# A quarter of a graph kernel's edges gathered on TensorE in four hops, the adjacency build moved to hop 0, and layer norms drawn ahead of the item rows

**Profile.** The page is one execution under the profiler, slowest core; times in us unless marked ns, Lnnn a source line. Parts: engine busy times, 40 slices in busy tenths (PEclk is TensorE's granted clock), DMA queues, the critical chain, the costliest instruction groups (busy, mean ns, idle before and its releaser), DMA issues.

```text
span 6845.6 us, 96638 instructions
## 1 busy us (share of the span) xinstructions
PE 4376.4 (64%) x19868; PEld 3750.0 (55%) x19869; DVE 3891.7 (57%) x8767; ACT 421.2 (6%) x1401; POOL 4169.3 (61%) x4109
## 2 busy tenths in 40 slices
PE   2754554634778888866666645666654666664899
PEld 1443453523668888865555544555544555553899
DVE  5764655777866666636666635666644666654211
ACT  0111111110000000000000000000000000001100
POOL 1477775731037777767777776777776777774000
PEclk9655555556975555555555555555555555555999
DMA  1344465423642222222222222222222222232576
GB/s 40 104 140 122 143 152 125 145 64 94 178 112 75 74 75 75 75 56 74 75 75 75 75 58 73 74 75 74 75 66 66 74 75 74 75 73 79 187 271 233
DMA packets 540070, 671.65 MB, mean 98 GB/s; under 512 B 102862, under 2 KB 425131, under 8 KB 529996
## 3 DMA queue, kind: packets, MB, share of 16 engines
q0 software_dynamic: 143584, 320.73, 17.7%
q1 hardware_dynamic: 393026, 345.94, 16.5%
q10 hardware_dynamic: 3418, 4.48, 0.2%
HBM read 511.17 MB, written 160.80 MB: 98 GB/s over the span
## 4 chain that ended last, share of the span: by engine, by line
POOL 46%; issue 32%; PE 10%; DVE 6%; DMA 4%; SPq 1%; ACT 1%; POOLq 0%; DVEq 0%; ACTq 0%; PEldq 0%; PEld 0%
POOL U L675 45%; PE ps L1093 6%; DMA U<-edge_fe 2%; PE ps L880 1%; DVE U L1500 1%; DVE U L1472 1%; SPq L545 1%; DVE U L1197 1%; DVE U L1113 1%; PE ps L956 1%; SPq L582 0%; DMA U<-tab_he,stage 0%; DVE U L1284 0%; DMA tab_f<-U 0%; PE ps L1058 0%
## 5 line engine op out<-in xcount | busy, mean ns | idle before, releaser
L675 POOL DMA_INDIRECT U<-tab_f,stage x3224 | 3239.1, 1005 | 1353.0 <-issue 979.9
L880 PE MATMUL ps<-U 128*125 128x128 f32 x8160 | 2131.7, 419 | 1280.2 <-DVE U L1197 1279.5
L880 PEld LDWEIGHTS ps<-U 128*125 128x125 f32 x8160 | 1731.5, 301 | 1491.3 <-issue 1491.2
L1137 DVE TENSOR_TENSOR U<-dloc,iota_p 128x500 f32<-128x500 f32 x1225 | 839.7, 686 | 1623.8 <-DMA U<-tab_f,stage 1566.0
L675 POOL DMA_INDIRECT U<-tab_he,stage x806 | 854.0, 1060 | 475.1 <-issue 239.8
L868 PE MATMUL ps<-gap 128*128 128x125 f32 x2816 | 828.3, 448 | 117.2 <-DVE gap L1160 64.9
L868 PEld LDWEIGHTS ps<-gap 128*128 128x128 f32 x2816 | 661.9, 325 | 276.6 <-DVE gap L1160 273.3
L1197 DVE TENSOR_TENSOR U<-U,ex_it 128x512 f32<-128x512 f32 x1020 | 705.4, 692 | 0.0
L981 PE MATMUL ps<-U 125*128 x1632 | 421.5, 440 | 218.4 <-ACT U L775 218.4
L877 PEld LDWEIGHTS ps<-w_it,U 128*125 128x125 f32 x1632 | 435.3, 327 | 221.2 <-issue 221.2
L1172 DVE SCALAR_TENSOR_TENSOR gap<-gap,U,ps 128x125 f32<-128x125 f32 x1408 | 483.3, 343 | 109.0 <-DVE gap L1172 18.4
(11 more groups left out here) (241 smaller groups left out, 2450.2 us busy)
## 6 DMA issues: line engine op xcount, KB each, us to landing
adj<-gap SPq DMA_DIRECT2D x1408, 64.0 KB
edge_fe<-U SPq DMA_DIRECT2D x204, 256.0 KB, 2.5
U<-edge_fe SPq DMA_DIRECT2D x204, 256.0 KB, 3.0
U<-tab_f,stage POOLq DMA_INDIRECT x3224
ex_it<-adj SPq DMA_DIRECT2D x30, 1600.0 KB, 6.2
U<-adj SPq DMA_DIRECT2D x30, 1600.0 KB, 6.1
fe_a<-adj SPq DMA_DIRECT2D x15, 1600.0 KB, 6.1
U<-tab_he,stage POOLq DMA_INDIRECT x806
```

The costliest lines, as they stand in the source:

```text
L675: pool.indirect_dma_start(to[:, k, j, :], None, table, bass.IndirectOffsetOnAxis(ap=stage[:, k, j:j + 1], axis=0)).then_inc(got[k], 16)
L880: mm = nc.tensor.matmul(ps[0:BN, bass.ds(b * F, F)], hot[:, k, j, :], ga[:, k, j, :], start=False, stop=False, skip_group_check=True)
L1137: return v.tensor_tensor(to[:, (k + ahead) % SLOTS], dloc[:, bass.ds(item_of(r, k, ahead), G)].unsqueeze(2).to_broadcast([P, G, BN]), iota ...
```

**Timings so far.**

| what | value |
| --- | --- |
| median of 3 executions | 6847.19 us |
| profiled execution, its own time | 6847.41 us |
| its span | 6845.6 us |
| mean granted TensorE clock, share of full speed | 0.577 |
| PE / PEld busy | 4376.4 us (64%) / 3750.0 us (55%) |
| DVE busy | 3891.7 us (57%) |
| ACT busy | 421.2 us (6%) |
| POOL busy | 4169.3 us (61%) |
| chain that ended last | POOL 46%, issue 32%, PE 10%, DVE 6%, DMA 4% |

**Task.**

```python
h = relu(layernorm(x))
# layer 0: attention over the edges, then five hops
hn = layer_norm(h) * g1 + b1
fh, ft, fe = (hn @ W.T for W in (W_head, W_tail, W_ent))      # 8 heads of 16
e = sum_over_head(leaky_relu(fh[src] * ft[dst]) * attn) * log(deg)[dst] / 16
a = segment_softmax(e, dst)
f = fe
for _ in range(5):
    f = 0.85 * segment_sum(f[src] * a, dst) + 0.15 * fe
rst = f + h
x = x + rst + relu(layer_norm2(rst) @ W_ff1.T + b_ff1) @ W_ff2.T + b_ff2
# layer 1: three graph convolutions with D^-1/2 (A + I) D^-1/2, A[dst, src] = sum of edge_weight
h = relu(layernorm(x))
x = x + conv2(relu(conv1(relu(conv0(h)))))
```

**Change tried.** In hops 1 to 4 POOL gathers 12 of each 16 items, 612 a hop in 153 groups ("P"). The edges of the other 204 items are sorted again, into at most 500 items (125 groups, "E"), each of one cell: one target bucket and one pair of neighbouring source buckets. For such an item DVE makes two one-hots of the sources, TensorE multiplies them with the rows of the hop before, which lie in SBUF, into bank 7, DVE multiplies bank 7 with the shares, ACT makes the one-hot of the targets, and TensorE sums. A fixed string interleaves E and P groups. Ranks and positions for the second sort are worked out in the scoring stage, POOL scatters the payload in hop 0. The build of the adjacency goes to hop 0: 352 batches of four window items, two after each message group; a batch is one PSUM bank, into which TensorE also adds what the batch before carries over, and ACT copies it out. The one-hots of odd batches are ACT's. The weighted degrees are summed in the scoring stage. At the beginning the layer norms and the first transposes stand ahead of the conversion of the item rows, and the projections go in seven steps over two halves of PSUM.

```diff
+PC = 12
+PR = CHUNKS - PC
+PE_IN = PR * CI
+GATHER_ITEMS = PC * CI
+SUP = 2 * BN
+SB = -(-N_NODES // SUP)
+LAST_SUP = N_NODES - SUP
+CELLS = NB * SB
+EG = 125
+KI = EG * G
+EGB = -(-KI // P)
+PAY = HEADS + 1
+PGROUPS = GATHER_ITEMS // G
+PQ = PC // G
+HOP_ITERS, EPI, PPI = 12, 10, 12
+E_TAIL, P_TAIL = EG - HOP_ITERS * EPI, PGROUPS - HOP_ITERS * PPI
+UNITS, TAIL_UNITS = "EPEPEPPEPEPEPEPPEPEPEP", "EPPEPPEPPEPPEP"
+SRC_RING, P_RING = 5, 6
+P_AHEAD = 4
...
-BG = 2
-BUILD_HOPS = HOPS - 1
...
+            def store_windows(r, i):
+                _, to = nc.values_load_multi_w_load_instructions(
+                    target[0:1, bass.ds(r * (BPI * BG) + i * BG, BG)], engines=(sp.engine,), min_val=0,
+                    max_val=WINDOWS + WIN_SPARE - 1, skip_runtime_bounds_check_because="a window or a spare row after them")
+                sp.wait_ge(acc_ready, r * BPI + (i + 2))
+                for j in range(BG):
+                    sp.dma_start(adj[:, bass.ds(to[j], 1), :].rearrange("p w c -> p (w c)"),
+                                 win_acc[:, i % 2, j, :]).then_inc(acc_out[i % 2], 16)
...
+            src_groups = src_row_d[0:KI].rearrange("(e g) n -> e (g n)", g=G)
+            for n in range(1, HOPS):
+                with sp.Fori(0, EG // SRC_RING) as r:
+                    for k in range(SRC_RING):
+                        sp.wait_ge(hs_ready, r * (2 * SRC_RING) + 2 * (e_before(n) + k + 1))
+                        sp.dma_start(src_rows[:, k, :], src_groups[bass.ds(r * SRC_RING + k, 1), :].to_broadcast([BN, G * P])
+                                     ).then_inc(loaded[k], 16)
...
+            for i in range(PE_IN):
+                pool.indirect_dma_start(pay_d, bass.IndirectOffsetOnAxis(ap=pay_at[:, i:i + 1], axis=0),
+                                        pays[2 * i // PE_IN][:, i % (PE_IN // 2), :], None).then_inc(pay_moved, 16)
...
+                with pool.Fori(0, HOP_ITERS) as r:
+                    for i in range(PPI):
+                        gather_rows(s, r, i)
+                for i in range(P_TAIL):
+                    gather_rows(s, HOP_ITERS, i)
...
+            def hot_dst(s, r, i):
+                act.wait_ge(e_done, r * EPI + (e_before(s) + i + 1))
+                for j in range(G):
+                    nc.scalar.activation(hot[:, 2 + i % 2, j, :], iota_bn, ACT.Square, scale=-1.0,
+                                         bias=dst_s[:, bass.ds(r * (EPI * G) + (i * G + j), 1)]).then_inc(hd_link, 1)
+                act.wait_ge(hd_link, r * (EPI * G) + G * (ODD + e_before(s) + i + 1))
+                nc.scalar.activation(hot[:, 2 + i % 2].rearrange("p g n -> p (g n)"),
+                                     hot[:, 2 + i % 2].rearrange("p g n -> p (g n)"), ACT.Relu, scale=-1.0,
+                                     bias=1.0).then_inc(hd_ready, 1)
...
+            def odd_hot(r, i):
+                act.wait_ge(batch_done, r * BPI + (i + 1))
+                for j in range(BG):
+                    nc.scalar.activation(hot_p[:, 1, j, :], iota_p[:], ACT.Square, scale=-1.0,
+                                         bias=win_p[:, bass.ds(r * (BPI * BG) + (i * BG + j), 1)]).then_inc(hd_link, 1)
+                act.wait_ge(hd_link, r * (BPI // 2 * BG) + BG * (i // 2 + 1))
+                nc.scalar.activation(hot_p[:, 1].rearrange("p g n -> p (g n)"), hot_p[:, 1].rearrange("p g n -> p (g n)"),
+                                     ACT.Relu, scale=-1.0, bias=1.0).then_inc(odd_hots, 1)
+            with act.Fori(0, BUILD_ITERS) as r:
+                for i in range(BPI):
+                    if i % 2 == 0:
+                        odd_hot(r, i + 1)
+                    act.wait_ge(batch_done, r * BPI + (i + 3))
+                    act.wait_ge(acc_out[i % 2], r * (16 * BG * BPI // 2) + 16 * BG * (i // 2 + 1))
+                    nc.scalar.copy(win_acc[:, i % 2, :, 0:CELL], ps[:, 7 * BANK:7 * BANK + BG * CELL].rearrange(
+                        "p (j n) -> p j n", n=CELL)).then_inc(acc_ready, 1)
...
-            def sum_groups(s, r0, r1, building):
+            def first_hop(r0, r1, building):
                 with pe.Fori(r0, r1) as r:
                     for k in range(SLOTS):
-                        if building:
-                            pe.wait_ge(prod_ready, r * SLOTS + (steps_before(s) + k + 1))
-                            pe.wait_ge(acc_ready, r * SLOTS + (steps_before(s) + k + 1))
-                            for j in range(BG):
-                                mm = nc.tensor.matmul(ps[:, 7 * BANK + j * CELL:7 * BANK + (j + 1) * CELL],
-                                                      hot_p[:, k % 2, j, :], prod[:, k % 2, j, :],
-                                                      start=True, stop=True)
-                            mm.then_inc(cell_sums, 1)
                         buckets = buckets_of(pe, item_of(r, k))
-                        pe.wait_ge(msgs_ready, r * (2 * SLOTS) + (msgs_before(s) + 2 * (k + 1)))
+                        pe.wait_ge(msgs_ready, r * (2 * SLOTS) + (GROUPS + 1 + 2 * (k + 1)))
                         for j, b in enumerate(buckets):
-                            if s == 1:
-                                nc.tensor.matmul(ps[0:BN, bass.ds(b + W_SUMS, 1)], hot[:, k, j, :],
-                                                 w_it[:, bass.ds(r * PER_ITER + (k * G + j), 1)],
-                                                 start=False, stop=False, skip_group_check=True)
                             mm = nc.tensor.matmul(ps[0:BN, bass.ds(b * F, F)], hot[:, k, j, :], ga[:, k, j, :],
                                                   start=False, stop=False, skip_group_check=True)
                         mm.then_inc(groups_done, 1)
+                        if building:
+                            for i in (2 * k, 2 * k + 1):
+                                window_batch(r, i)
+            def window_batch(r, i):
+                _, at = nc.values_load_multi_w_load_instructions(
+                    slot_at.bitcast(I32)[0:1, bass.ds(r * (BPI * BG) + i * BG, BG)], engines=(pe.engine,), min_val=0,
+                    max_val=(BG - 1) * CELL, skip_runtime_bounds_check_because="a window at most one on from the item before")
+                _, (carry_,) = nc.values_load_multi_w_load_instructions(
+                    carry_at[:].bitcast(I32)[0:1, bass.ds(r * BPI + i, 1)], engines=(pe.engine,), min_val=0,
+                    max_val=2 * BG * ROW, skip_runtime_bounds_check_because="a row of the two halves or the zero row")
+                pe.wait_ge(acc_ready, r * BPI + (i + 1))
+                clear((7,))
+                nc.tensor.matmul(bank(7, CELL), ident[:], carry_from[:, bass.ds(carry_, CELL)],
+                                 start=False, stop=False, skip_group_check=True)
+                pe.wait_ge(batch_ready, r * (BPI // 2 * (2 * BG + 1)) + (i + 1) * BG + i // 2 + 1)
+                if i % 2:
+                    pe.wait_ge(odd_hots, r * (BPI // 2) + (i // 2 + 1))
+                for j, to in enumerate(at):
+                    mm = nc.tensor.matmul(ps[:, bass.ds(to + 7 * BANK, CELL)], hot_p[:, i % 2, j, :], prod[:, i % 2, j, :],
+                                          start=False, stop=False, skip_group_check=True)
+                mm.then_inc(batch_done, 1)
+            def gather_group(s, r, i):
+                _, bases = nc.values_load_multi_w_load_instructions(
+                    cell_base[0:1, bass.ds(r * (EPI * G) + i * G, G)], engines=(pe.engine,), min_val=0, max_val=NB - 2,
+                    skip_runtime_bounds_check_because="the lower of two neighbouring buckets")
+                pe.wait_ge(hs_ready, r * (2 * EPI) + 2 * (e_before(s) + SRC_RING + i + 1))
+                pe.wait_ge(e_msgs, r * EPI + (e_before(s) + i + 1))
+                for j, b in enumerate(bases):
+                    for c in range(2):
+                        mm = nc.tensor.matmul(bank(7)[:, j * F:(j + 1) * F], hot_s[:, i % 2, c, j, :],
+                                              na[0:BN, bass.ds(b + c, 1), :].rearrange("p b f -> p (b f)"),
+                                              start=(c == 0), stop=(c == 1))
+                mm.then_inc(gathered, 1)
+            def sum_group(s, r, i):
+                _, buckets = nc.values_load_multi_w_load_instructions(
+                    cell_bucket[0:1, bass.ds(r * (EPI * G) + i * G, G)], engines=(pe.engine,), min_val=0, max_val=NB - 1,
+                    skip_runtime_bounds_check_because="a count of cells over the cells of a bucket")
+                pe.wait_ge(hd_ready, r * EPI + (e_before(s) + i + 1))
+                pe.wait_ge(e_msgs, r * EPI + (e_before(s) + i + 2))
+                for j, b in enumerate(buckets):
+                    mm = nc.tensor.matmul(ps[0:BN, bass.ds(b * F, F)], hot[:, 2 + i % 2, j, :], ga_e[:, i % 2, j, :],
+                                          start=False, stop=False, skip_group_check=True)
+                mm.then_inc(e_done, 1)
```

(187 more changed lines are left out.)

638 lines of the change are left out of this document (455 added, 183 removed).

**Outcome.** The kernel now needs 1.0% less time.

The changed kernel took 6773.04 us (median of 6 executions, 6768.57 to 6781.65) against 6844.29 us for the kernel before: a ratio of 0.9896 (0.9883 to 0.9909), 71 us faster.

A forecast was written before the change was run, and what follows sets the result against it. POOL's gathers were taken to bound hops 1 to 4, DVE, TensorE and bank 7 hand-offs hop 0, TensorE scoring. 6847 - 920 + 710 + 80 - 15 + 20 = 6722 us; predicted 6720 us, range 6480 to 7120 us.

The forecast's parts named there:

- the same three terms: Whole kernel: hops 1 to 4 save 920 us, hop 0 loses 710 us, scoring loses 80 us.
- Main gain: fewer gathers: Hops 1 to 4: 612 gathers at 1.3 us plus 30 us hand-over, 826 us; taken as 850 a hop, 920 saved.
- TensorE's clock: Hops 1 to 4: TensorE needs 970 us a hop at the low clock, 600 at the high, which it gets part-time.
- The low clock was feared most for hop 0: Hop 0: waits for bank 7's copy bring the low clock; hop 0 1380 us, kernel 7090 us; slower overall 0.35.
- The price of a gather: Hops 1 to 4: a gather is 1.005 us busy and the next starts 1.3 us after it; 1.3 us kept after the change.
- Hop 0: Hop 0: 352 batches cost DVE 900 us, TensorE 800 at the high clock; with bank 7 hand-offs 1010 us, 710 lost.
- Scoring: Scoring: degree matmuls raise TensorE from 16 to 24 instructions, 5.5 us a group, making it the limit; ranking adds DVE work; 80 us lost.
- The beginning and the end: Start of the kernel: gains 15 us; behind the last sums: no change forecast.
- The 20 us for set-up between hops 0 and 1: Between hops 0 and 1: set-up costs 20 us.

**Why the prediction was right, and where it was wrong.**

The kernel got 71 us faster (ratio 0.9896): hops 1 to 4 gave back 974 us, and hop 0 with 760 us and scoring with 151 us took most of it again. The gain has one main cause, 194 of 806 gathers fewer in each hop; it stayed small mainly because of hop 0, where SP alone, issuing eight stores and a load for each group, needs about 1000 us, with TensorE's chain close behind. The forecast was 125 us faster, by the same three terms. That it came so near is in part luck: the hops and the beginning did 98 us better than forecast, hop 0, scoring and the end 136 us worse (in the two traces).

**Main gain: fewer gathers. Right.** The forecast said that POOL sets the pace of hops 1 to 4 at 1.3 us a gather, so that the 612 gathers left make a hop 826 us long; it took 850 us. Measured were 836.2 us, POOL without a gap in its work within a hop. Without any of the work that TensorE does in place of those gathers a hop still took 804.2 us, so that work is hidden, but for 35 us.

**TensorE's clock. Right in its effect, not in its reason.** TensorE was said to need 970 us a hop at the low clock, so that it would be nearly always busy and get the high clock for a part of the time. It was granted 0.89 to 0.94 of full speed while 72 to 76% busy, though in hop 1 of the kernel before, 87% busy, it had stayed at 0.50. The low clock was feared most for hop 0, where TensorE waits in each batch; granted were 0.93 to 0.96 of full speed in its steady part.

**The price of a gather. A missing step.** 1.3 us was carried over from the kernel before as if it were POOL's own. It depends on what DVE does meanwhile: a gather that starts under a DVE instruction with both inputs in SBUF, and 0.2 us or more ahead of its end, ends 0.81 to 0.83 us behind it (181 of 181 in a stretch of the kernel before), and DVE's comparisons by `tensor_scalar` lengthen gathers too. With the build left out of the hops of the kernel before, a gather took 960 ns (1005 with it, on another chip) and the kernel 98.6 us less, 25 us a hop; with DVE's one-hots of the sources left out of the changed kernel, 964 ns in place of 1023 and 37 us less a hop, on that same chip. The change took the first burden away and put the second in its place. With both left out, hops took 1043.3 and 801.6 us there: 242 us for 194 gathers, 1.25 us each. That the whole change brought 243.4 us, close to the 252 us of 1.3 us each, is in part luck: in the two traces one burden stands for the other within 2 us, while on that chip the new one is 12 us a hop larger.

**Hop 0. The size nearly right (710 forecast, 760 measured), the reason wrong.** The forecast had hop 0 go from 300 to 1010 us, measured were 332 and 1092. It added DVE's 900 us and hand-offs through bank 7; but DVE is only 69% busy in hop 0, about 750 us. The step that failed is that it counted no issue of DMAs. SP issues eight stores and a load for each group, 5.7 us, in 176 groups: about 1000 us by itself. With all compute of the build left out, hop 0 was 24 us shorter, 1069.2 us; with the same stores issued by two engines and no compute it was 726.0 us. That a wrong cause gave nearly the right size is luck. TensorE's chain (two batches, a message group, one wait for the copy) is the second limit at 5.6 us: with two of the eight stores given to ACT and all compute kept, hop 0 was 31 us shorter; with the head of each batch (clearing and carry) left out as well, 90 us (on another chip). Two limits that are nearly equal each look harmless when they are taken away alone. Before the change the same 1408 stores were spread over four hops, two to a group of 5.3 us, and SP had time to spare.

**Scoring. The term mis-sized: 80 us forecast, 151 us measured.** The forecast said that the degree matmuls raise TensorE from 16 to 24 instructions a group, 5.5 us, which is POOL's pace, and that ranking adds work on DVE; it gave one small price for both. The count is wrong: the traces show 12 and 20, because a transposition is one instruction. The step still holds, by another way: with 20 instructions TensorE is 84% busy, 4.6 us of a group of 5.4, and waits 0.9 us in each group for ACT's copy of the transposed one-hots, so nothing is left. What the forecast had too low is what happens when both meet. They compound. While POOL sets the pace, a burst of DVE work is caught up with: without the degree matmuls the first 14 iterations took 15 us more than before. Without the ranking they took 12 us more; with both, 89 us. In quiet iterations the degrees cost nothing (152.2 against 152.6 us for seven), near the end 14.5 us for eight. Leaving the degrees out made scoring 112 us shorter, leaving out the ranking 73 us, each against its neighbour on the same chip.

**The beginning and the end. Small.** Layer norms ahead of the item rows gave 38.8 us where 15 were forecast. Behind the last sums 15.5 us were lost that had not been forecast: the load of the inputs is now issued behind the sums, and the trace shows DVE idle for 15.51 us until it has landed, where the kernel before does not wait. No run put it back. The 20 us for set-up between hops 0 and 1 are part of the 836.2 us.

**What stays open.** How the comparisons by `tensor_scalar` bring gathers and DVE's other operations to meet, what the third limit in hop 0, at 5.1 to 5.3 us a group, is made of beyond the loop read from the trace, and why the kernel before varies by 0.7% between chips while the stages of the changed kernel hardly do (scoring 1330.5 to 1340.4 us, hop 0 1091.8 to 1092.9 us). The 71 us were measured on one chip. The gain may be smaller where the kernel before is quick; that was not measured. An estimate for the chip where it took 6793 us: the kernel without the source one-hots took 6617 us, and four hops of 37 us more make 6764 us, so some 29 us faster.

**What to carry to other kernels.**

Count the issuing engine like any other: stores times the time from one to the next (here 0.52 us), plus the reading of their addresses, belongs in the table of the stage beside TensorE and DVE. Where work moves from a stage with slack to one without, ask for each engine and each queue what it had to spare there, and expect added loads to compound once the slack is gone. Work hidden under GpSimd's indirect DMAs is free only if DVE's part of it does not hold the gathers up; compare the mean of one gather with and without it, and look at what DVE runs when a long one starts.

**What the runs showed of the hardware.**

- SP started a store of 128 rows of 512 bytes, with an address from a register, every 0.52 us, whether the data were computed or constant; with the reading of the addresses eight took it 4.4 us. The DMA instruction by itself shows 0.33 us on SP and 0.34 to 0.37 us on ACT (medians); a load of 256 KB shows 0.35 us.
- An indirect gather of 128 rows took 0.94 to 0.95 us when nothing held it up. Where it started under a DVE instruction with both inputs in SBUF, 0.2 us or more ahead of that one's end, it ended 0.81 to 0.83 us behind that end (181 of 181 gathers between 2000 and 2700 us of the kernel before). Under a multiplication with one input in PSUM it took 0.94 to 0.96 us (40 of 40, changed kernel without the source one-hots). Means over a kernel were 0.960 to 1.027 us.
- TensorE kept 0.93 to 0.96 of full speed through the steady part of the changed hop 0 at 78 to 79% busy, with a wait of 0.75 us in each group. It came into this hop at 0.50 and was granted 1.00 between 1750 and 1775 us, some 20 to 45 us behind its start; in hop 1 of the kernel before it was 87% busy and stayed at 0.50.
